# One of four squared tiles is summed by TensorE instead of GpSimd in a two-layer graph kernel

## What was changed

GpSimd makes two additions in place of three: squares 0 and 1, then square 2. Square 3 gets a buffer of its own, which ScalarE may write once TensorE has read the last sample's. TensorE waits for both `square_sum` and square 3 and sums them in the same PSUM column, with a pair of accumulating matmuls for each 128 nodes: eight in place of four.

```diff
-        square = sb("square", [P, 2, C])
+        square = sb("square", [P, 3, C])
...
                 eng.tensor_tensor(square_sum[:, :], square[:, 0, :], square[:, 1, :], ALU.add).then_inc(squares_added, 1)
-                for t in range(2, HT):
-                    eng.wait_ge(squared, 4 * s + t + 1)
-                    eng.wait_ge(squares_added, 3 * s + t - 1)
-                    eng.tensor_tensor(square_sum[:, :], square_sum[:, :], square[:, t % 2, :],
-                                      ALU.add).then_inc(squares_added, 1)
+                eng.wait_ge(squared, 4 * s + 3)
+                eng.wait_ge(squares_added, 2 * s + 1)
+                eng.tensor_tensor(square_sum[:, :], square_sum[:, :], square[:, 0, :], ALU.add).then_inc(squares_added, 1)
...
                     eng.wait_ge(hid_ready, 4 * s + t + 1)
-                    if t >= 2:
-
-                        eng.wait_ge(squares_added, 3 * s + 1)
+
+                    slot = (0, 1, 0, 2)[t]
+                    if t == 2:
+                        eng.wait_ge(squares_added, 2 * s + 1)
+                    elif t == 3:
+                        wait(eng, square_psum, s)
                     else:
-                        wait(eng, squares_added, 3 * s)
-                    eng.activation(square[:, t % 2, :], hid[:, t, :], ACT.Square).then_inc(squared, 1)
+                        wait(eng, squares_added, 2 * s)
+                    eng.activation(square[:, slot, :], hid[:, t, :], ACT.Square).then_inc(squared, 1)
...
-                eng.wait_ge(squares_added, 3 * (s + 1))
-                for t in range(NT):
-                    last = eng.matmul(ps[:, SQ_BANK, SQ_COL + t:SQ_COL + t + 1], square_sum[:, tile(t)], ones_col[:, :],
-                                      start=True, stop=True)
+                eng.wait_ge(squares_added, 2 * (s + 1))
+                eng.wait_ge(squared, 4 * (s + 1))
+                for t in range(NT):
+                    dst = ps[:, SQ_BANK, SQ_COL + t:SQ_COL + t + 1]
+                    eng.matmul(dst, square_sum[:, tile(t)], ones_col[:, :], start=True, stop=False)
+                    last = eng.matmul(dst, square[:, 2, tile(t)], ones_col[:, :], start=False, stop=True)
                 last.then_inc(square_psum, 1)
```

## What the kernel has to compute

```python
def layer0(x, adj, W1, b1, gamma, beta, W2, b2):
    h = relu(hypergraph_conv(x, adj, W1, b1))      # [16, 512 nodes, 512 hidden]
    mu = mean(h, axis=-1)
    var = mean((h - mu) ** 2, axis=-1)             # the kernel: mean(h*h) - mu*mu
    h = (h - mu) * rsqrt(var + 1e-5) * gamma + beta
    return hypergraph_conv(h, adj, W2, b2) + x

def layer1(X, A, ...):
    alpha = A * exp(leaky_relu(s_j + s_i + ab))
    T = alpha / (sum(alpha, axis=-1) + 1e-12)
    H = 0
    for k in range(3):
        H = H + X @ Wk[k] + bk[k]
        X = T @ X
    return relu(H)

x = layernorm(x + layer0(x, adj, ...))
x = layernorm(x + layer1(x, adj, ...))
```

## Where the time went without the edit

| what | value |
|---|---|
| time, median of 3 runs | 916.63 us (915.16 to 917.18) |
| time of the profiled execution | 917.11 us, span 915.3 us |
| TensorE matmul busy | 862.3 us, 94% of the span |
| TensorE weight load busy | 817.0 us, 89% |
| VectorE busy | 671.0 us, 73% |
| ScalarE busy | 493.5 us, 54% |
| GpSimd busy | 222.5 us, 24% |
| mean granted TensorE clock | 0.967 of full speed |
| chain that ended last, by engine | TensorE 74%, ScalarE 11%, GpSimd 6%, VectorE 4% |
| GpSimd additions at line 423 in that chain | 5% of the span |

### One profiled run, no edit

One profiled execution on the slowest core, in us unless ns is written; L12 is line 12 of the kernel. 1 busy time (PEld: TensorE's weight loads), 2 busy tenths in 40 slices (PEclk: granted clock), 3 DMA queues, 4 the chain that ended last, 5 costly groups with the idle time before them and its releaser, 6 DMA issues.

```text
span 915.3 us, 16205 instructions
## 1 busy us (share of the span) xinstructions
PE 862.3 (94%) x6240; PEld 817.0 (89%) x6240; DVE 671.0 (73%) x1656; ACT 493.5 (54%) x1048; POOL 222.5 (24%) x203
## 2 busy tenths in 40 slices
PE   5879999999999999999999999999999999999985
PEld 5769998989999898999989899998999989899875
DVE  5785876868787686877768677686867768687674
ACT  3527356383754638375373836638374463847442
POOL 2421132222213222122232213223221322222101
PEclk9989999999999999999999999999999999999997
DMA  9010101111020110201111020111102011000001
GB/s 269 2 46 24 47 1 47 48 46 47 2 90 4 47 47 25 70 1 49 44 48 47 1 93 1 47 47 47 48 1 77 18 47 48 21 27 1 24 1 46
DMA packets 29869, 37.61 MB, mean 41 GB/s; under 512 B 2656, under 2 KB 21216, under 8 KB 29792
## 3 DMA queue, kind: packets, MB, share of 16 engines
q1 hardware_dynamic: 27936, 34.48, 11.9%
q10 hardware_dynamic: 1856, 2.10, 0.7%
HBM read 28.19 MB, written 8.39 MB: 40 GB/s over the span
## 4 chain that ended last, share of the span: by engine, by line
PE 74%; ACT 11%; POOL 6%; DVE 4%; issue 3%; DMA 1%; ACTq 0%; POOLq 0%; SPq 0%; DVEq 0%
PE ps L1063 66%; POOL square_sum L423 5%; ACT square L579 3%; PE ps L1076 3%; ACT expo L534 2%; PE ps L1135 2%; ACT att_hi L545 2%; PE ps L1106 1%; PE ps L1160 1%; ACT expo L539 1%; ACT hid_hi L566 1%; DMA x_sb<-in_x_dram 1%; ACT hid L568 1%; PE ps L1181 1%; ACT z L558 1%
## 5 line engine op out<-in xcount | busy, mean ns | idle before, releaser
L495 ACT ACTIVATE edge_hi<-ps,Be 128x256 fp32r<-128x256 f32 x128 | 51.8, 472 | 159.6 <-DVE Be L765 147.1
L432 POOL TENSOR_TENSOR rstd<-var_eps,minus_half 128x4 f32<-128x4 f32 x16 | 30.5, 1903 | 255.1 <-DVE var_eps L840 255.1
L1063 PE MATMUL ps<-edge_hi,incT 128*128 128x256 f32 (+1 forms) x512 | 86.0, 289 | 3.3 <-DVE edge_lo L768 2.4
L667 DVE TENSOR_TENSOR att_lo<-expo,att_hi 128x512 fp32r<-128x512 f32 x64 | 73.0, 1179 | 21.5 <-ACT att_hi L545 21.5
L1063 PE MATMUL ps<-node_hi,inc 128*128 128x256 f32 (+1 forms) x512 | 83.7, 285 | 1.7 <-ACT node_hi L584 1.6
L1063 PE MATMUL ps<-node_lo,inc 128*128 128x256 f32 x512 | 82.4, 283 | 0.0
L1063 PE MATMUL ps<-edge_lo,incT 128*128 128x256 f32 x512 | 82.2, 282 | 0.0
L1063 PEld LDWEIGHTS ps<-edge_hi,incT 128*128 128x128 f32 x512 | 70.6, 191 | 4.4 <-issue 2.8
L1063 PEld LDWEIGHTS ps<-node_hi,inc 128*128 128x128 f32 x512 | 70.7, 191 | 2.5 <-ACT node_hi L584 2.5
L1063 PE MATMUL ps<-wk_hi,XT_hi 128*128 128x260 f32 (+1 forms) x256 | 70.3, 356 | 1.0 <-DVE XT_lo L667 1.0
L1063 PEld LDWEIGHTS ps<-edge_lo,incT 128*128 128x128 f32 x512 | 70.4, 190 | 0.7 <-DVE edge_lo L776 0.4
(11 more groups left out here) (144 smaller groups left out, 2230.4 us busy)
## 6 DMA issues: line engine op xcount, KB each, us to landing
adj_sb<-in_adj_dram SPq DMA_DIRECT2D x16, 1024.0 KB, 5.3
x_sb<-in_x_dram SPq DMA_DIRECT2D x16, 512.0 KB, 4.8
out_dram<-out_sb SPq DMA_DIRECT2D x16, 512.0 KB, 3.2
adjT<-in_L_gnn_W_dram ACTq DMA_DIRECT2D x2, 512.0 KB, 8.2
X_pair<-in_L_gnn_Wk_dram ACTq DMA_DIRECT2D x1, 768.0 KB, 11.0
z<-in_L_gnn_Wv_dram ACTq DMA_DIRECT2D x1, 256.0 KB, 11.6
z<-in_L_gnn_aw_dram SPq DMA_DIRECT2D x1, 256.0 KB, 6.4
z<-in_L_gnn_bk_dram SPq DMA_DIRECT2D x2, 128.0 KB, 6.9
```

The costliest lines, as they stand in the source:

```text
L432: eng.tensor_tensor(rstd0[:, :], var_eps0[:, :], minus_half[:, :], ALU.pow).then_inc(rstd0_ready, 1)
L495: eng.activation(edge_hi[:, t, 0:D], src, ACT.Copy, scale=Be[:, t:t + 1]).then_inc(edge_hi_ready, 1)
L667: eng.tensor_tensor(dst, src, high.bitcast(f32), ALU.subtract).then_inc(done, 1)
L1063: last = eng.matmul(dst[:, 0:width], stationary, moving, start=(n == 0), stop=(n == len(terms) - 1))
```

## Expected

TensorE was taken to bound the loop: 15 passes x (0.97 added matmuls - 1.61 idle time) = -9.6 us, and -18 us from the clock, -27.7 us together, gave 889 us, 8 times in 10 between 881 and 908 us.

## Timing with the edit

Run time went down by 3.4%.

The changed kernel takes 884.61 us (median of four runs, 883.85 to 887.55), against 915.89 us for the kernel before in the runs beside it: a ratio of 0.9663, 95% interval 0.9637 to 0.9689. It is faster by 31.3 us.

The account below looks back on a forecast made before the run.

Parts of the forecast that it names:

- The wait would go almost wholly: Ahead of the matmuls that sum the squares, TensorE's 1.61 us of idle time per pass goes almost wholly.
- The halt costs a second time, by the clock: Behind the wait, 86 matmul pieces lose 1.51 us when the clock falls, in about 12 of 15 passes: 18 us.
- the doubt: Behind the one-column matmuls the clock still falls: half the passes, about 898 us; all that fell before, 907 us.
- The price of the added matmuls: Four more one-column matmuls on TensorE's own path add about 0.97 us in each pass.
- No new wait behind the sum: VectorE's and ScalarE's work behind the sum starts earlier along with it, with no new wait there; no size given.
- The way to a slower kernel: Accumulating pairs cost twice the single matmuls and the clock falls every pass: +24 us, about 940 us; slower, chance 0.05.

## Looking back

### Why the prediction was right, and where a size was off

The prediction said 889 us, with 881 to 908 as its range; the kernel takes 884.6 us, 31.3 less than before. The main cause is that TensorE no longer stands still for GpSimd's last addition, and that its clock no longer falls behind that halt.

- **The wait would go almost wholly: right.** Before, TensorE's weight loads stood idle for 1.61 us in a pass until GpSimd's third addition ended. Now the second ends at 454.58 us and TensorE's next load starts at 454.63, while the one before it is still running. With a third addition put back that TensorE had to await, the kernel took 939.2 us; with the same addition awaited by nobody, 886.7 us. So it was the wait, not GpSimd's work. The price of the wait by itself is a difference of two runs: passes of 52.9 us where the wait was filled with useless matmuls, 51.3 us where it was gone and no matmul was added, 1.6 us in a pass and about 24 us in 15.

- **The halt costs a second time, by the clock: right, and its size held.** Before, the granted clock stood at 0.50 behind the halt, the 1.2 GHz level, in 12 of 15 passes, and the same work then took 12.5 us in place of 11.0. The prediction put this at 12 x 1.51 = 18 us. Its 12 is the count of the trace; the mean clock of 0.967, from which it said that it was estimated, does not give that number alone, as falls outside the loop's passes are part of the mean too (0.85 between 50 and 60 us). The kernel before with its wait kept, but filled with twelve useless matmuls, took 898.8 us, 18.2 less. The Trainium skill's page TensorE: Matmul & The Clock Gate, section Part 1: The HAM clock gate, says that the slow clock is the default state and that activity releases it; by that rule filler work should keep it up, and this run agrees.

- **The clock was named as the doubt, and the doubt did not come true.** The prediction feared that nearly 2 us of one-column matmuls would leave TensorE too little occupied, and gave about 898 us if the clock fell in half of the passes; 898 is half of the 12 passes in which it fell before, half of all 15 would be 900. The clock is 1.00 behind every sum in the loop of the kernel after. Idle time and one-column matmuls together did bring it down: with a third addition awaited there were 1.45 us of idle time ahead of the same sixteen loads, and it fell in 14 of 15 passes.

- **The price of the added matmuls: a size that was off.** The prediction took 0.97 us for four more matmuls, the busy time of their eight loads. That counts the tail of the last load, under which the next work begins. From load to load the four of before took 0.89 us, and with the four added ones left out, so that the fourth square is missing from the sum, a pass was 0.90 us shorter. With 0.89 a pass gains 1.61 - 0.89 = 0.72 us, not 0.64; the traces show 52.89 - 52.18 = 0.71 us between passes at the full clock. That makes 1 us more over 15 passes.

- **The sum left out what lies ahead of the loop's first sum of squares.** In the profiled executions the kernel after is 33.2 us shorter, and 93.51 - 89.91 = 3.6 us of that are won before that sum starts. The wait right ahead of it, 1.61 us, is one of the prediction's 15; the other 2 us are not in its sum. The clock had a fall there too: between 50 and 60 us the mean granted clock was 0.85 before and is 1.00 after. How much of this is the change's own is not shown. With a third addition that nobody awaits the clock was down between 50 and 60 us again (0.83), and also between 20 and 30 us (0.83, against 1.00 in the kernels before and after); that kernel reaches the loop's first sum 3.6 us later than the kernel after, and its passes are as short.

- **No new wait behind the sum: right.** The prediction held that the work of VectorE and ScalarE would move ahead along with it. TensorE is busy for 52.00 of 52.00 us in the passes of the kernel after.

- **The way to a slower kernel did not happen.** For that, each matmul of a pair had to cost twice as much as a single one, and the clock had to fall in every pass. Eight matmuls in pairs take 1.80 us, 0.225 each; four single ones took 0.89, 0.223 each.

The account by runs: the clock 18 us, the wait 24 us, the added matmuls -13 to -15 us (without them the kernel took 871.5 us, against 884.6 and, with the unawaited addition, 886.7), 27 to 29 us together. With about 2 us at the start that is 29 to 31 us, near the 31.3 measured.

### What to carry to other kernels

Where the engine that bounds the kernel waits once in a pass, look at what it does behind the wait as well: here a halt of 1.6 us cost another 1.5 us through the clock in 12 of 15 passes. Among the totals only the mean clock of 0.967 hinted at it; windows of 1 us show it outright, at 0.50. Moving work onto the bounding engine can pay if it ends a wait that is longer than the work: 0.9 us of matmuls bought 1.6 us of idle time and the clock. Price short matmuls from the start of one load to the start of the next piece of work, not by their busy time.

### What the runs showed of the hardware that was not expected

- Useless work held the clock up as well as useful work did. Twelve matmuls of 240 columns, 1.44 us of loads, put into the idle time of the kernel before kept the clock at 1.00 behind all 15 sums of the loop and brought 18.2 us, more than half of what the change brought.
- A fall of the clock is not of one size. Before the change it was about 3.4 us at 0.50 in each of the 12 passes; with the wait put back ahead of the sixteen loads for one-column matmuls it lasted more than 6 us in four passes, from within the one-column matmuls on, and the work behind took 13.4 to 13.7 us in place of 12.5.
- One more GpSimd addition beside them takes VectorE's 128 x 512 subtractions from a median of 686 ns to 1060. The Trainium skill's page SBUF — State Buffer, section SBUF: two separate sides, says that VectorE and GpSimd share a port pair that one of them holds for a whole instruction, VectorE also when it reads two inputs from SBUF, as these subtractions do; the two medians agree with it. The pass of 52.18 us in both kernels shows that it cost nothing there.
